# The three rotation products of a graph layer's second stage: VectorE or GpSimd

### Which function is being tuned?

```python
def _L1_gnn_ref(features, abs_distances, rel_vec, edge_index, w1, b1, w2, b2):
    src, dst = edge_index
    R = relu(abs_distances[:, None] @ w1 + b1) @ w2 + b2       # 384 radial weights of each edge
    Y = spherical_harmonics(rel_vec)
    Fj = features[src]                                        # 8 scalars and 8 vectors of 3
    for i, (mo, lo) in enumerate(RS):                         # RS = [(8, 0), (8, 1)]
        for j, (mi, li) in enumerate(RS):
            ...
            for k, lf in enumerate(range(abs(lo - li), lo + li + 1)):
                C = _W3J[lo, lf, li]
                Yf = Y[:, lf * lf:(lf + 1) * (lf + 1)]
                acc = acc + _NORM[i] * einsum('euv,ef,evi,ofi->euo', Rb[..., k], Yf, Fb, C)
    msg = concatenate(msg_blocks, -1)
    return zeros(N, 32).at[dst].add(msg)

x = _layernorm(x + _L0_gnn_ref(x, ...))
x = _layernorm(x + _L1_gnn_ref(x, edge_weight, edge_attr_3, edge_index, ...))
x = _layernorm(x + _L2_gnn_ref(x, ...))
x = _layernorm(x + _L3_gnn_ref(x, ...))
```

### Which lines change?

The three products of the gathered vectors with the rotation entries leave VectorE's `couple1`. GpSimd makes them in a new stage `rotate1`, which stands in its loop behind `fetch` and works on the group one behind the gathers. The products' buffer `ctmp` gets two halves (group parity). `rotate1` of group g waits for the group's gathers and for `l1_coupled` of g - 1, and then signals `l1_rotated`; `couple1` waits for that signal behind the two products that it keeps. `ptmp` and `prod0`, which shared the buffer `late`, get memory of their own.

```diff
-        c1f, c0f, ctf, ptf, p1f = carve(late, (2 * GC * 3 * F, 2 * GC * 2 * 8, 6 * GC * 3 * 8, GC * 8 * 3,
+        c1f, c0f, ctf, p1f = carve(late, (2 * GC * 3 * F, 2 * GC * 2 * 8, 12 * GC * 3 * 8,
                                                        GC * 8 * 3 * F))
-        ctmp = ctf.rearrange("p (i c q v) -> p i c q v", i=3, c=GC, q=6)
-        ptmp = ptf.rearrange("p (c v i) -> p c v i", c=GC, v=8)
+        ctmp = ctf.rearrange("p (s i c q v) -> p s i c q v", s=2, i=3, c=GC, q=6)
+        ptmp = sb("ptmp", [P, GC, 8, 3])
-        prod0 = ctf[:, 0:GC * 8 * 16].rearrange("p (c u w) -> p c u w", c=GC, u=8)
+        prod0 = sb("prod0", [P, GC, 8, 16])
...
-            steps(pool, [(fetch("l1", [(states[0:U_D, :], kept_g[:, :, AT_1], 0), (states[0:U_D, :], get_d[:, :], F)], ["l1_coupled"]), 0)], unroll=2 * UNROLL)
+            def rotate1(g, s, k, turn):
+
+                hold(rows_in.sem(s), rows_in.after("l1", s, k + 1))
+                hold(S("l1_coupled"), g - 1)
+                f1 = row[:, s, :, 8:F].rearrange("p c (v i) -> p c v i", i=3)
+                for i in range(3):
+                    at = AT_ROT + 6 * i
+                    last = pool.tensor_tensor(ctmp[:, s % 2, i, :, :, :],
+                                              kept_g[:, bass.ds(g * GC, GC), at:at + 6].unsqueeze(3).to_broadcast([P, GC, 6, 8]),
+                                              f1[:, :, :, i].unsqueeze(2).to_broadcast([P, GC, 6, 8]), ALU.mult)
+                last.then_inc(S("l1_rotated"), 1)
+
+            steps(pool, [(fetch("l1", [(states[0:U_D, :], kept_g[:, :, AT_1], 0), (states[0:U_D, :], get_d[:, :], F)], ["l1_coupled"]), 0), (rotate1, 1)], unroll=2 * UNROLL)
...
-                v.tensor_tensor(ptmp[:, :, :, :], y1s.unsqueeze(2).to_broadcast([P, GC, 8, 3]), f1, ALU.mult)
-                for i in range(3):
-                    at = AT_ROT + 6 * i
-                    last = v.tensor_tensor(ctmp[:, i, :, :, :], kept_g[:, here, at:at + 6].unsqueeze(3).to_broadcast([P, GC, 6, 8]),
-                                           f1[:, :, :, i].unsqueeze(2).to_broadcast([P, GC, 6, 8]), ALU.mult)
+                last = v.tensor_tensor(ptmp[:, :, :, :], y1s.unsqueeze(2).to_broadcast([P, GC, 8, 3]), f1, ALU.mult)
                 yield chain(last)
+                dve.wait_ge(S("l1_rotated"), g + 1)
                 v.tensor_reduce(cpl0[:, b, :, 8:16], ptmp[:, :, :, :], AX, ALU.add)
-                yield chain(v.tensor_tensor(ctmp[:, 0, :, :, :], ctmp[:, 0, :, :, :], ctmp[:, 1, :, :, :], ALU.add))
+                yield chain(v.tensor_tensor(ctmp[:, b, 0, :, :, :], ctmp[:, b, 0, :, :, :], ctmp[:, b, 1, :, :, :], ALU.add))
                 for q in range(2):
                     two = slice(3 * q, 3 * q + 3)
-                    last = v.tensor_tensor(t1[:, :, :, :, 1 + q], ctmp[:, 0, :, two, :], ctmp[:, 2, :, two, :], ALU.add)
+                    last = v.tensor_tensor(t1[:, :, :, :, 1 + q], ctmp[:, b, 0, :, two, :], ctmp[:, b, 2, :, two, :], ALU.add)
```

### What does the profiler show before the change?

How to read it: one execution, slowest core, us unless ns; L and a number is a source line. 1 busy time by engine, 2 the same in 40 slices (tenths; PEclk the granted TensorE clock), 3 DMA queues, 4 the chain that set the end, 5 groups by cost and what they waited for, 6 DMA issues and landing times.

```text
span 3004.6 us, 35255 instructions
## 1 busy us (share of the span) xinstructions
PE 1702.2 (57%) x7305; PEld 1320.8 (44%) x7305; DVE 2140.0 (71%) x4286; ACT 519.7 (17%) x1857; POOL 2015.1 (67%) x2109
## 2 busy tenths in 40 slices
PE   0001101144427997888888885555498657777773
PEld 0000000144414554666666664443255456666663
DVE  7599978988876886999999995555653345555552
ACT  0001100233322221121222211000243301111111
POOL 7777777477764774776666653777577745777775
PEclk9999995555555655555555555555576578887886
DMA  8812121476632433111111111221122300000000
GB/s 62 76 38 64 43 58 24 105 166 146 149 85 47 96 87 80 24 27 24 26 26 26 25 25 24 38 38 36 24 48 47 53 14 13 16 17 17 17 17 11
DMA packets 408368, 147.24 MB, mean 49 GB/s; under 512 B 326006, under 2 KB 382217, under 8 KB 408296
## 3 DMA queue, kind: packets, MB, share of 16 engines
q1 hardware_dynamic: 301024, 63.98, 10.9%
q0 software_dynamic: 62720, 39.11, 8.2%
q10 hardware_dynamic: 44552, 43.40, 6.8%
HBM read 67.42 MB, written 66.20 MB: 44 GB/s over the span
## 4 chain that ended last, share of the span: by engine, by line
DVE 38%; issue 23%; POOL 16%; PE 13%; DMA 4%; ACT 2%; DVEq 2%; another core or an unknown queue 1%; POOLq 0%; ACTq 0%; SPq 0%
POOL row L609 11%; PE bank L944 8%; DVE late L1817 5%; POOL out L623 5%; DVE early L1454 4%; DVE early L1880 4%; DVE msg L1827 3%; DVE early L1455 3%; DVE late L1800 2%; DMA row<-edge_x,win 1%; DVE msg L1824 1%; PE bank L795 1%; PE bank L807 1%; DVE early L1718 1%
## 5 line engine op out<-in xcount | busy, mean ns | idle before, releaser
L609 POOL DMA_INDIRECT row<-states,win x784 | 766.7, 978 | 322.9 <-issue 222.4
L641 POOL DMA_INDIRECT row<-in_x,win x392 | 392.8, 1002 | 126.2 <-issue 114.9
L944 PE MATMUL bank<-late,zs 128*128 128x128 f32 x1568 | 278.6, 360 | 154.2 <-DVE msg L1890 144.6
L1718 DVE TENSOR_TENSOR_SCAN early<-flag,early,bank 32x512 f32<-32x512 f32 x192 | 241.2, 1256 | 152.5 <-DMA flag<-cont_d 59.1
L944 PEld LDWEIGHTS bank<-late,zs 128*128 128x128 f32 x1568 | 270.7, 273 | 166.5 <-issue 166.5
L1880 DVE TENSOR_TENSOR early<-bank,kept_g 128x2048 f32<-128x2048 f32 x49 | 112.3, 2291 | 250.1 <-PE bank L935 250.1
L727 PE MATMUL bank<-ident,early 128*128 128x128 f32 x116 | 38.6, 445 | 433.0 <-DVEq L1468 374.1
L609 POOL DMA_INDIRECT row<-edge_x,win x196 | 210.3, 1073 | 90.5 <-issue 50.9
L623 POOL DMA_INDIRECT out<-row,win_p x196 | 205.9, 1050 | 89.8 <-issue 57.2
L623 POOL DMA_INDIRECT out<-early,win_p x196 | 194.7, 993 | 92.7 <-issue 57.5
L609 POOL DMA_INDIRECT row<-res_g,win x196 | 209.4, 1069 | 66.3 <-issue 54.0
(11 more groups left out here) (372 smaller groups left out, 3762.6 us busy)
## 6 DMA issues: line engine op xcount, KB each, us to landing
flag<-cont_d SPq DMA_DIRECT2D x196, 64.0 KB
states<-early SPq DMA_DIRECT2D x49, 256.0 KB
row<-states,win POOLq DMA_INDIRECT x784
kept_g<-in_x ACTq DMA_DIRECT2D x39, 320.0 KB, 3.6
states<-kept_g ACTq DMA_DIRECT2D x39, 320.0 KB
out<-kept_g ACTq DMA_DIRECT2D x39, 320.0 KB
kept<-row SPq DMA_DIRECT2D x147, 64.0 KB
row<-in_x,win POOLq DMA_INDIRECT x392
```

What stands on the lines that cost most here:

```text
L609: pool.indirect_dma_start(dest, None, tab, bass.IndirectOffsetOnAxis(win[:, turn, j, slot, c:c + 1], 0))\
L641: pool.indirect_dma_start(row[:, s, c, j * F:(j + 1) * F], None, x, bass.IndirectOffsetOnAxis(win[:, turn, j, s, c:c + 1], 0))\
L944: last = pe.matmul(psum[1 + s % 2][:, 0:P].rearrange("p (c e) -> p c e", c=GC), w3_d[:, q, :], v3[:, q, :, :], start=(q == 0), stop=(q == 15))
L1718: v.tensor_tensor_scan(agg[:, s, :], flag[:, s, :], bank(s)[0:F, :], 0.0 if first else agg[:, (s - 1) % FEW, GE - 1:GE], ALU.mult, ALU.add)\
```

### What were the times without the change?

| what | value |
|---|---|
| time, median of 3 runs | 2998.54 us (2995.91 to 3000.34) |
| time of the profiled execution | 3006.4 us |
| span of its profile | 3004.6 us |
| busy over the whole span: PE, PEld, DVE, ACT, POOL | 1702.2, 1320.8, 2140.0, 519.7, 2015.1 us |
| second layer (100 us from 1600 us on): PE, PEld, DVE, ACT, POOL | 84.12, 67.31, 92.51, 20.34, 62.62 us |
| granted TensorE clock in that stretch | 0.50, which is 1.2 GHz |

### What was expected?

VectorE bounds the second layer at 12.77 us a group; afterwards GpSimd does, at 11.2 + 2.0 + 0.4 - 0.4 - 0.2 = 13.0 us. 49 groups x 0.2 us cost about 10 us: 3008 us, range 2966 to 3042 us.

### Did it help?

Change in run time: -0.99%.

| what | before | changed |
|---|---|---|
| median time | 2997.30 us (2995.91 to 3000.34) | 2967.28 us (2961.98 to 2970.29) |
| ratio | | 0.9901, 95% interval 0.9889 to 0.9912 |
| profiled execution, its span | 3006.4, 3004.6 us | 2965.8, 2963.4 us |
| from the layer's first gather to its last L1824 (now L1833) reduction, both from the traces | 632.9 us | 599.0 us |

The kernel became 30 us faster. The two spans differ by 41.2 us, more than the medians, as the profiled execution of before lies above its timed runs; 33.8 us of the 41.2 lie in the second layer, and the rest is before and behind it. The layer's own number is the one that fits the medians.

What follows compares the result with a forecast made beforehand.

Steps and rivals of the forecast that it cites:

- VectorE paced the layer: Second layer: VectorE, busy 92.51 of 100 us, sets the pace at 12.77 us a group, with GpSimd close behind.
- the pace would pass to GpSimd: Second layer after the change: GpSimd needs 13.0 us a group, VectorE alone 11.55 us, costing about 10 us over 49 groups.
- the gain on VectorE: Second layer: three products of 0.405 us leave VectorE, 1.2 us a group, all of it on the path.
- The own pace of VectorE: Second layer: without the three products VectorE alone would need 11.55 us a group.
- GpSimd's cycle, put at 13.0 us: Second layer, GpSimd per group: 11.2 + 2.0 + 0.4 - 0.4 = 13.2 us, less about 0.2 us of semaphore latency.
- The three products were put at 2.0 us: GpSimd, second layer: each product of 192 elements estimated at 0.55 to 0.8 us, 2.0 us for three.
- The turns between gathers and products: GpSimd, second layer: 0.4 us more a group from last product to next gather, from gaps of 0.81 against 0.31 us.
- GpSimd's own work: Second layer before the change: 12.77 us a group less 1.6 us waiting for couple1, about 11.2 us.
- the stalls of gathers beside VectorE's products: GpSimd gathers, second layer: 0.4 us a group comes back once VectorE's three products of two SBUF operands are gone.
- semaphore latency: GpSimd, second layer: about 0.2 us a group no longer seen when it never waits.
- The opposite case in the prediction: Second layer: products about 0.5 us each, fewer gather stalls, GpSimd fits 12.2 us; gain 27 us, to 2971 us; faster 0.36.

### Why was the prediction wrong?

The forecast was 3008 us, slower, and the kernel takes 2967.28 us, 30 us (1.0%) faster.

**The main cause.** In the second layer VectorE set the pace, and the three products stood on its path at 1.05 us a group: with the new buffers alone, and the products left on VectorE, the kernel took as long as before (ratio 1.0004), and with the products made by nobody it took 1.6% less (3012.34 us before, 2966.45 us without them, 46 us). GpSimd, which had waited 75 us in the layer for VectorE, can make them in 1.56 us a group (1.67 us for the three, less 0.11 us, see below) and keep VectorE's new pace almost exactly: 11.87 us a group for its cycle, 11.88 us for the layer, 11.95 us for VectorE without any products. Of the 48 us of the layer that VectorE's relief is worth, the change got 34; the other 14 went where GpSimd is the slower of the two, at the head and in the first dozen groups of the layer.

**Right: VectorE paced the layer. Half right: the pace would pass to GpSimd.** In the changed kernel GpSimd never waits for VectorE, and one more product of the same size on it cost 24.6 us (0.50 us a group), so it has next to no slack. But only in the first dozen groups does VectorE start its reduction right behind GpSimd's products; later the products are ready 0.4 to 0.9 us early, and the two engines are equal to within 0.1 us a group. Which of them holds the other there is not shown. TensorE does not: VectorE waits for it nowhere in the looped part.

**Slightly off: the gain on VectorE.** It was put at 3 x 0.405 = 1.2 us; the pace fell by 1.05 us in the changed kernel and by 0.98 us with the products left out. The mean of one instruction counts overlap twice: three of them in a row span 1.07 us in the timeline of before. The own pace of VectorE was put at 11.55 us and is 11.95 us. Of the 0.40 us, 0.24 are that price, and 0.16 are the pace of before: 12.77 us was read from two neighbouring groups, but every fourth group takes 13.3 us, and the mean is 12.93.

**The step that failed: GpSimd's cycle, put at 13.0 us, was 11.87 us.** Three terms were too large.

- The three products were put at 2.0 us and took 1.67 us. Each was put at 0.55 to 0.8 us, and the mean is 0.596 us, but they overlap, so the number to use is the span of the three.
- The turns between gathers and products were put at +0.4 us, after the 0.81 us behind a window copy. That 0.81 us is no cost of changing from one kind of instruction to the other: it follows a semaphore on which GpSimd waits for its own copy, as the next gather reads it. The products have no such reader on GpSimd, and the two turns together are 0.03 + 0.16 us, 0.11 us less than the 0.30 us gap between gathers that they replace.
- GpSimd's own work was put at 11.2 us, then less 0.4 us for the stalls of gathers beside VectorE's products and 0.2 us for semaphore latency, so 10.6 us. It is 10.3: 8 gathers at 1.25 us from start to start, and 1.16 us more in every fourth group for the window. The 11.2 us was a pace and a wait from different stretches. The pace, 12.77 us, is that of the layer's later groups; the wait, 1.6 us, is the mean from 1208 to 1800 us, and in the first 14 groups of the layer GpSimd, with four slots to fill, ran ahead at 10.0 to 11.3 us a group and waited 0.9 us in all. The rows of the kernel before for 1400 to 1700 us alone are these:

```profile
L609 POOL DMA_INDIRECT row<-states,win x186 | 189.1, 1017 | 101.6 <-issue 52.4 <-DVEq L1828 44.3 <-POOL win L569 4.9
...
L569 POOL CAST win<-kept_g 128x16 int32 x6 | 1.2, 205 | 9.7 <-DVEq L1828 9.7
```

That is 54.0 us of waiting in 23.25 groups, 2.3 us a group, and 12.93 - 2.3 = 10.6 us of own work. Less the 0.4 us it is 10.2, next to the 10.3 of the changed kernel; no run shows the 0.2 us of latency, and these numbers leave no room for it. This mix of two stretches alone decided the direction: with 10.6 for 11.2 us the prediction's sum is 12.4 us, less than its 12.77 us of before, and so faster.

With 10.3 + 1.6 us the sum would have been the pace that was measured. 49 x 1.05 = 51 us, less the 14 us of the head and the first groups, which the prediction didn't see, is 37 us, near the 34 us of the layer. The opposite case in the prediction (GpSimd fits into 12.2 us, 2971 us) came within 4 us of the result, and its mechanism is the one that was measured, but the closeness is partly luck: it put the gain at 0.55 us a group, half of the 1.05 us measured, and had no loss at the head.

**Missed: the head of the layer.** A stage "one group behind" on GpSimd delays VectorE's first group by the 8 gathers between: VectorE waited 10.08 us, and its sums began 8.9 us later after the first gather. With VectorE making group 0's products itself, nothing was won (2981.29 us, against 2981.12 us for the changed kernel on the same chip): the wait moved to group 1, 9.13 us. GpSimd's stream is the bound from the first gather on and through the first groups, and behind them VectorE is as slow, so repair at one group doesn't help.

**The port.** VectorE's three products of two SBUF operands had also stretched gathers on GpSimd that met them (2.17 instead of 0.94 us; 19 of the layer's 392 gathers took over 1.5 us, and none in the changed kernel). With them gone a gather takes 0.952 us on average instead of 1.005 us: 0.4 us a group, as predicted. In the run in which both engines made the products, gathers were at 1.006 us again. The Trainium skill, GPSIMD Engine Reference, section 1 (Specifications), says that GpSimd shares its SBUF interfaces with VectorE and contends with VectorE instructions that have two SBUF inputs; the traces agree: in the run in which both engines made the products, GpSimd's three took 2.80 instead of 1.67 us and VectorE's small one 0.70 instead of 0.24 us where they met. The Trainium skill, GPSIMD Engine Reference, section 3.1 (Elementwise — side-by-side cycle accounting), gives about 2.6 cycles per element for a `tensor_tensor` on GpSimd, and its section 1 a clock of 1.2 GHz. As an estimate from that page, 192 elements are 416 ns without the instruction's fixed cost, and the traces show 556 to 596 ns; what the rest is made of, no run here shows.

### What carries over to other kernels?

When work moves to an engine that waits, build that engine's cycle from the start-to-start times of its instructions (here 8 x 1.25 us and a window every fourth group), not from the pace less its waits; if you must subtract, take pace and waits from the same stretch, one in which the waits are steady, and over whole turns of the loop. Ask of every gap that you copy from a neighbouring row what it waits for: a gap behind a semaphore on an own result is not the price of another instruction. When the receiving engine ends up full, it bounds the stage from its first instruction on, so look at the head of the stage as well, and put no more on it: a fourth product of 0.53 us cost 0.50 us in every group.

### What did the runs show of the hardware?

GpSimd's elementwise products of 192 fp32 elements overlap a little back to back (0.596 us each by the mean, 1.67 us for three), start 0.03 us behind an indirect gather and give way to the next after 0.16 us. The clash of two-operand products between VectorE and GpSimd can cost either side, where they meet: from 1400 to 1700 us of the changed kernel, where they do not, VectorE's small products took 0.22 and 0.24 us; with one more product on GpSimd, which moved the meeting, they took 0.36 and 0.59 us. It does not cost both alike: where VectorE's three products met GpSimd's three, GpSimd's took 2.80 instead of 1.67 us, and VectorE's kept their 1.07 us.
